# The first feed-forward stage: products, scales, clips and splits in another order

## The diff under test

TensorE's list has the four fp8 products ahead of the product that adds up the weight sums. VectorE copies xqT before it makes the context's codes, and reads the sums and makes the weight scales after the residual of the fp8 stage. ScalarE scales the third weight after both ternary conversions. VectorE clips the second weight right behind the normalised rows. GpSimd starts its first low parts when `Ak_ready` is signalled, which VectorE does after its small preparations of attn2, in place of `hq_ready`, signalled before them.

```diff
@@ gpsimd
             inverse_root("ffn0")
-            pool.wait_ge(sem("hq_ready"), NT)
+            pool.wait_ge(sem("Ak_ready"), 1)
             low_parts(range(EARLY_SPLIT))
@@ scalar
-            for j, w in enumerate((w1T, w3T, w2T)):
+            def scale_weights(j):
+
+                w = (w1T, w3T, w2T)[j]
                 rows = w.shape[0]
                 A.activation(w, w, ACT.Identity, bias=rounding[0:rows, 0:1], scale=wscale[0:rows, j:j + 1]
                              ).then_inc(sem("wr_ready"), 1)
...
+            scale_weights(0)
+            scale_weights(1)
             ternary(0)
             ternary(1)
+            scale_weights(2)
@@ tensor
             turn16("fp8", 0)
 
-            pe.wait_ge(sem("wsum_ready"), 3)
-            pe.matmul(ps[:, 4, 0:3], ones[:, :], wsum[:, :], start=True, stop=True).then_inc(sem("wsum_all_ready"), 1)
             pe.wait_ge(sem("fp8_xqT_ready"), 1)
             pe.wait_ge(sem("ctxq_ready"), 1)
             for t in range(NT):
...
                 ins.then_inc(sem("fp8_ready"), 1)
+            pe.wait_ge(sem("wsum_ready"), 3)
+            pe.matmul(ps[:, 4, 0:3], ones[:, :], wsum[:, :], start=True, stop=True).then_inc(sem("wsum_all_ready"), 1)
             idle_products("ffn0")
@@ vector
             fp8_scales(ps[:, 1, P:P + 4], W_EPS, qsw[:, :], dsw[:, :])
+            dve.wait_ge(sem("fp8_xq_turned"), 1)
+            V.tensor_copy(xqT.rearrange("p k t -> p (k t)"), bank16(0)[:, 0:KD * T]).then_inc(sem("fp8_xqT_ready"), 1)
             ch.do(V.tensor_tensor(groups(xnf), groups(ctxTf), spread(qsw[:, :]), ALU.mult))
             ch.sync()
             round_fp8(ctxqf, xnf, tmp[:, :]).then_inc(sem("ctxq_ready"), 1)
             dve.wait_ge(sem("ctxq_ready"), 1)
 
-            dve.wait_ge(sem("wsum_all_ready"), 1)
-            ch.do(V.tensor_scalar(wmean[:, :], ps[:, 4, 0:3], 1.0 / (F0 * D), QEPS, ALU.mult, ALU.max))
-            ch.sync()
-            V.reciprocal(wscale[:, :], wmean[:, :]).then_inc(sem("wscale_ready"), 1)
-            dve.wait_ge(sem("fp8_xq_turned"), 1)
-            V.tensor_copy(xqT.rearrange("p k t -> p (k t)"), bank16(0)[:, 0:KD * T]).then_inc(sem("fp8_xqT_ready"), 1)
...
+            dve.wait_ge(sem("wsum_all_ready"), 1)
+            ch.do(V.tensor_scalar(wmean[:, :], ps[:, 4, 0:3], 1.0 / (F0 * D), QEPS, ALU.mult, ALU.max))
+            ch.sync()
+            V.reciprocal(wscale[:, :], wmean[:, :]).then_inc(sem("wscale_ready"), 1)
+
             norm_stats("ffn0", x_tile)
...
             clip_weights(0)
             normed("ffn0", to_mean0(x_tile))
+            clip_weights(1)
             ch.do(V.tensor_reduce(amr[:, :], xn[:, :, :], AX.X, ALU.max, apply_absolute_value=True))
...
             V.tensor_scalar(xq.rearrange("p t d -> p (t d)"), xnf, ROUND, None, ALU.subtract).then_inc(sem("ffn0_xq_ready"), 1)
 
-            clip_weights(1)
             dve.wait_ge(sem("ffn0_xq_turned"), 1)
```

## What the kernel has to compute

```python
x = x + L0_xattn(layernorm(x), ctx)      # fp8-quantised product: "fp8"
x = x + L0_ffn(layernorm(x), w1, w2, w3) # ternary weights: "ffn0"
x = x + L1_xattn(layernorm(x), ctx, mask)# "attn1"
x = x + L1_ffn(...)                      # "moe1", then attn2, moe2, moe3, attn3, moe4

def weight_quant(w):
    scale = 1.0 / clip(mean(abs(w)), EPS)
    return clip(round(w * scale), -1, 1) / scale
def act_quant(x):
    scale = 127.0 / clip(max(abs(x), axis=-1), EPS)
    return clip(round(x * scale), -128, 127) / scale
def bitlinear(x, w): return act_quant(x) @ weight_quant(w).T
h = silu(bitlinear(x, w1)) * bitlinear(x, w3)
ffn0 = bitlinear(h, w2)
```

## Where the time went without the edit

| what | us |
|---|---|
| time, median of 3 runs | 343.77 (341.49 to 352.81) |
| profiled execution, its own time | 340.74 |
| its span, slowest core | 339.0 |
| TensorE busy | 288.3 (85%) |
| VectorE busy | 209.0 (62%) |
| ScalarE busy | 160.5 (47%) |
| GpSimd busy | 136.9 (40%) |

### One profiled run, no edit

How to read it: one execution, slowest core, us unless ns; L and a number is a source line. 1 busy time by engine, 2 the same in 40 slices (tenths; PEclk the granted TensorE clock), 3 DMA queues, 4 the chain that set the end, 5 groups by cost and what they waited for, 6 DMA issues and landing times.

```text
span 339.0 us, 5330 instructions; the slowest of 8 cores (336.3 to 339.0 us)
## 1 busy us (share of the span) xinstructions
PE 288.3 (85%) x1896; PEld 225.7 (67%) x1896; DVE 209.0 (62%) x543; ACT 160.5 (47%) x334; POOL 136.9 (40%) x96
## 2 busy tenths in 40 slices
PE   1076749997998979999998999999887997899996
PEld 0032535687976767777665899998674774478885
DVE  5869993658865843433277977777697686452121
ACT  0575554353311438564562555554223556276651
POOL 2010174004710252500273788884324700059970
PEclk9997995799999979999999999999999999999999
DMA  6999844081600000000042566448046000379500
GB/s 176 279 279 340 276 150 140 0 245 32 194 13 2 0 0 2 0 2 2 2 134 54 173 197 174 125 111 305 7 141 233 0 2 0 122 259 288 172 1 15
DMA packets 13566, 39.38 MB, mean 116 GB/s; under 512 B 2603, under 2 KB 4139, under 8 KB 13323
## 3 DMA queue, kind: packets, MB, share of 16 engines
q1 hardware_dynamic: 13539, 39.04, 37.9%
HBM read 38.90 MB, written 0.13 MB: 115 GB/s over the span
## 4 chain that ended last, share of the span: by engine, by line
PE 64%; DVE 20%; issue 4%; DMA 4%; ACT 4%; POOL 2%; SPq 1%; DVEq 0%; POOLq 0%
PE ps L973 15%; PE ps L985 8%; PE ps L1245 7%; PE ps L1261 4%; DMA big<-in_w2T 4%; PE ps L1085 4%; PE ps L1128 2%; PE ps L1118 2%; PE ps L1104 2%; PE ps L1167 2%; PE ps L1042 2%; POOL rstd L418 2%; DVE stats L1288 1%; PE ps L1062 1%; DVE xn L1319 1%
## 5 line engine op out<-in xcount | busy, mean ns | idle before, releaser
L425 POOL TENSOR_TENSOR rounded<-raw,rounded 128x768 fp32r<-128x768 f32 (+1 forms) x43 | 74.1, 1734 | 76.0 <-ACT rounded L502 53.4
L973 PE MATMUL ps<-x_hi,rounded 128*128 128x256 f32 x312 | 52.0, 289 | 1.2 <-POOL rounded L425 0.7
L973 PEld LDWEIGHTS ps<-x_hi,rounded 128*128 128x128 f32 x312 | 43.0, 193 | 2.1 <-POOL rounded L425 1.0
L502 ACT CAST rounded<-raw 128x768 fp32r<-128x768 f32 (+1 forms) x43 | 33.7, 795 | 18.1 <-PE ps L985 16.0
L418 POOL TENSOR_TENSOR rstd<-rtmp,neghalf 128x2 f32<-128x2 f32 (+1 forms) x10 | 7.4, 738 | 74.2 <-DVE rtmp L1301 50.6
L985 PE MATMUL ps<-rounded,h_hi 128*128 128x256 f32 x172 | 29.1, 292 | 5.4 <-DVE h_hi L1675 5.4
L613 ACT ACTIVATE small<-ps 128x256 f32<-128x256 f32 x43 | 16.5, 384 | 34.4 <-PE ps L973 34.3
L973 PE MATMUL ps<-x_lo,rounded 128*128 128x256 f32 x156 | 31.6, 284 | 0.0
L791 PE MATMUL ps<-zero,ident 128*128 128x512 bf16 x126 | 30.2, 392 | 0.0
L985 PEld LDWEIGHTS ps<-rounded,h_hi 128*128 128x128 f32 x172 | 23.6, 192 | 7.9 <-DVE h_hi L1675 6.2
L1669 DVE TENSOR_TENSOR small<-ps,small 128x256 f32<-128x256 f32 x43 | 18.0, 420 | 16.4 <-ACT small L613 10.2
(11 more groups left out here) (306 smaller groups left out, 609.8 us busy)
## 6 DMA issues: line engine op xcount, KB each, us to landing
raw<-in_moe_w SPq DMA_DIRECT2D x35, 384.0 KB, 3.6
big<-in_moe_w SPq DMA_DIRECT2D x10, 768.0 KB, 7.3
raw<-in_moe_w SPq DMA_DIRECT2D x6, 768.0 KB, 7.9
big<-in_Wo SPq DMA_DIRECT2D x1, 2048.0 KB, 16.8
raw<-in_moe_w SPq DMA_DIRECT2D x8, 256.0 KB, 3.0
big<-in_WuqT SPq DMA_DIRECT2D x1, 768.0 KB, 11.0
big<-in_w1T SPq DMA_DIRECT2D x1, 704.0 KB, 7.2
big<-in_w3T SPq DMA_DIRECT2D x1, 704.0 KB, 9.5
```

The costliest lines, as they stand in the source:

```text
L425: G.tensor_tensor(w_lo[n % SPLIT][:, 0:width], raw[:, n % RAW, 0:width], w_hi[n % SPLIT][:, 0:width].bitcast(F32), ALU.subtract).then_inc( ...
L502: A.copy(w_hi[n % SPLIT][:, 0:width], raw[:, n % RAW, 0:width]).then_inc(sem("w_hi_made"), 1)
L973: ins = pe.matmul(ps[:, c % GU, j * T:(j + 1) * T], w[j][:, k, :], v[:, k, :], start=(i == 0), stop=(i == len(passes) - 1))
```

## A guess before measuring

Small VectorE, GpSimd and ScalarE steps were taken to bound the kernel until attn1's normalised rows (50.68 us), TensorE afterwards. Sum: 343.8 - 2.3 (earlier norm) - 4.5 (full clock) = 337.0 us, range 333.5 to 342.0.

## On the chip

Change in run time: -1.0%.

| | us |
|---|---|
| after, median of 4 runs | 338.73 (337.15 to 340.09) |
| before, beside it, median of 4 | 342.78 (341.49 to 352.81) |
| ratio after to before | 0.990, 95% interval 0.9858 to 0.9943 |
| profiled execution after, its own time | 337.15 |
| its span, slowest core (core 5) | 335.3 |

The gain is 1.0% of 342, some 3.4 us (2.0 to 4.9). Disturbed runs are left out of every ratio here; the profiled execution of one experiment (GpSimd's wait alone) was such a run, so only what happens up to attn1's rows is read from it.

A forecast was written before the change was run, and what follows sets the result against it.

The forecast's parts named there:

- ffn0's first product 2.3 us earlier, and hq too: First stage: with the fp8 products ahead of the weight sums, ffn0's first product and quantised hidden rows come 2.3 us earlier.
- That gain is mostly absorbed, by casts that wait for raw weights; y0 stays near 44.8: ffn0: ScalarE copies hqT only after three casts waiting for raw weights, so ffn0's output products stay ready near 44.8 us.
- What pays is the other part: Before attn1: GpSimd's splits behind three VectorE preparations of 1.75, 1.75 and 1.68 us, which hold VectorE to 46.8 us.
- The norm starts 2.3 us earlier: attn1's norm: VectorE waits for y0 alone, the norm starts 2.3 us earlier and xn is ready near 48.3 us.
- A shorter pause keeps the full clock, 4.5 us: attn1: TensorE's pause shrinks from 3.92 to about 1.6 us; full clock saves up to 5 us, 4.5 likeliest.
- The sum of 6.8 us: Whole kernel: 2.3 us from the earlier norm and 4.5 us from the clock, taken from 343.8 us.
- The feared case: ffn0's output and attn1: TensorE idles until hqT, half clock from near 42 us; 1.5 us lost against 2.3 gained, 343 to 345.

## Afterwards

### Why the forecast held only in part

The main cause of the gain is the new order of the first stage. Without the GpSimd part it kept the whole gain: 0.987 of the time before (0.9793 to 0.9946), against 0.990 for the whole change (0.9858 to 0.9943). It moved ffn0's quantised hidden rows from 42.4 to 39.6 us (mean of the cores). VectorE's small preparations start right behind them and had ended at 47.9 us, 2.5 us after ffn0's output products (y0 below); with the order alone they end at 44.8 us in the mean, before y0 on five cores of eight although GpSimd's splits slow them, and 0.2 to 1.1 us behind it on three. With the whole change attn1's rows are ready 1.7 us earlier, TensorE's pause ahead of them falls from 4.4 to 1.3 us, its clock stays up more often, and the stretch from attn1's transposes to the router's products shrinks from 16.8 to 14.5 us. That clock is the larger part: with the old order kept and only that pause filled with idle products, the time was 0.9931 of the time before (0.9897 to 0.9965). Which of the order's five moves counts was not tested; in the traces the fp8 products, freed of the wait for the weight sums, start at 17.1 us instead of 20.8 in the mean.

Point by point:

- "ffn0's first product 2.3 us earlier, and hq too" (hq are the quantised hidden rows): right. Measured 2.5 and 2.8 us in the mean.
- "That gain is mostly absorbed, by casts that wait for raw weights; y0 stays near 44.8": the mechanism was right and its size too mild. y0 came 1.0 us later (45.4 to 46.5 in the mean). The casts ended at 40.9 us instead of 40.2 in the mean, and on five cores they were what the first copy of the turned hidden rows waited for last. On the other three it was the turning itself, and there the load of attn2's output weights was overlooked: TensorE's query products wait for it, the pause there reached 5.0 us, and the clock fell to half for query or idle products that stand ahead of the turning. With that load taken out of the wait, the casts moved behind the copies and attn1's reciprocal root ahead of GpSimd's splits, y0 came at 42.9 us. Why the raw weights came later was not tested.
- "What pays is the other part", GpSimd's splits behind VectorE's small preparations for attn2: this step failed. Alone it gave a ratio of 0.9947 (0.9906 to 0.9988). It shortened three preparations from over 1.6 us to 0.17 us each (the forecast's "under 0.1" for like ones is their step in the chain; each took 0.11 to 0.17), but pushed the three splits (5.35 us) in front of attn1's reciprocal root, which then waited until 47.47 us on a core whose variance was ready at 46.07. In the new order it gave nothing that the time can show: 337.80 us with it and 337.77 us without it, pauses filled in both, each known to half a per cent; the rows came 0.7 us earlier with it. The forecast took the two parts as independent terms. They are two ways to the same 2 us: VectorE must be free when y0 is done.
- "The norm starts 2.3 us earlier", as VectorE waits for y0 alone: that did happen. From y0 to attn1's rows it took 3.6 us instead of 6.4, 2.8 us less, of which y0's own delay took 1.0; the rows came 1.7 us earlier. The new order nearly does this without the GpSimd part: 3.9 us from y0 to the rows.
- "A shorter pause keeps the full clock, 4.5 us": the mechanism was right. Idle products in the pause of the kernel before, with rows as late as ever, took the stretch from 16.8 to 14.5 us and the time to 0.9931 (0.9897 to 0.9965). The term was sized from one core, the only one on which the half clock lasted to 64 us (stretch 18.9 us); on the other seven it was 16.2 to 16.7 us, against 14.05 at full clock. Measured in the mean: 2.3 us.
- The sum of 6.8 us (2.3 and 4.5) was therefore too large. Measured were 4.0 us at the router's products and, by the ratio, 3.4 us in the time; 338.73 us lies inside the range of 333.5 to 342.0 and 1.7 us above the forecast of 337.0. It lies that near by luck: the sum starts from 343.8 us, and the kernel before, measured beside it, took 342.78, so 1.0 us of the excess in the gain was cancelled by the starting time.
- The feared case, TensorE idle until the turned hidden rows are copied (hqT) and the clock at half near 42 us, did happen, on cores 6 and 7 (0.50 from 41 to 46 us). It delayed y0 by some 2 us there, but hardly touched attn1's clock (stretches of 14.1 and 14.4 us). TensorE's own slowed products behind y0 (1.98 and 1.70 us on core 6, where core 5 took 1.08 and 1.03) ran until attn1's rows were ready, and no pause was left.

The Trainium skill, page "TensorE: Matmul & The Clock Gate", section "HAM oscillation — how this bites in real kernels", says that a wait for a DMA between bursts of products lets the clock fall, so that the next burst starts slow. This trace agrees: after the pause of 4.96 us that the load ended, the granted clock was 0.50 from 34 to 37 us, and ten idle products took 3.06 us where they took 2.32 before.

### What to carry to other kernels

Before adding two gains, ask whether both free the same engine ahead of the same event; then only one of them counts. A stage that is moved earlier meets loads that are not moved: look up the landing time of everything its successors wait for, all arrays that share a semaphore included. And size a clock effect over all cores, as the core that the page shows may be the worst one.

### What was not expected of the hardware

Once at half, the clock can stay there under steady work. Windows of the kernel before, core 4, where TensorE was hardly idle behind 53 us and nearly all work was fp32 products:

```profile
53.00:54.00 1.00, 1.00 (x4) 0.50 0.62 240
...
58.00:59.00 1.00, 1.00 (x7) 0.50 0.16 60
...
63.00:64.00 1.00, 1.00 (x3) 0.50 0.00 0
64.00:65.00 1.00, 1.00 (x9) 0.95 0.00 0
```

That is 11 us. The Trainium skill, the same page, section "What's actually happening", says that sustained activity brings the full clock back; it came back here too, but on this core later than on the seven others, where it was back between 57 and 61 us. Why the cores differ was not tested.

A 64 x 64 copy on VectorE took 0.17 us alone and 1.83 us beside GpSimd's splits, and a split took 1.8 us (5.36 / 3); a one-row mask of 256 elements took 0.27 us and 1.66 us in the same way. The Trainium skill, page "SBUF — State Buffer", section "Who interferes with whom", describes the port pair that VectorE and GpSimd share as a lock held for a whole instruction. These rows agree: three preparations (64 x 64, 64 x 32 and 128 x 2) lasted about as long as one split each, whatever their size, and a fourth, a 64 x 32 copy that came between two splits, 0.16 to 0.17 us.
